# Eight residual layers on four turns: two written lanes in place of seventeen paired steps

## The chip, the cores and the metric

The kernel runs on one core of a Trainium2 chip. The metric is the device time of one launch in microseconds (us); three runs of the kernel before gave 1859.57, 1866.73 and 1870.88 us, and their median is 1866.73 us. Times inside a launch come from one profiled execution, read by the hardware profiler, and count from its first instruction.

## The reference, cut to what matters

`x` is 8 sequences of 256 rows with 128 features, `ctx` has the same shape. Eight layers follow each other, each adding to `x` with a learned gate; each reads the layer norm of the whole row:

```python
x = x + tanh(g_xattn[0]) * cross_attention0(layernorm(x), ctx)   # 16 heads of 8, relu on q, k, v
x = x + tanh(g_ffn[0])   * top2_of_8_selu_experts(layernorm(x))  # 128 -> 512 -> 128, every expert computed
x = x + tanh(g_xattn[1]) * cross_attention1(layernorm(x), ctx)   # 16 heads of 8, adj and mask added to scores
x = x + tanh(g_ffn[1])   * bitlinear_mlp(layernorm(x))           # quantised 128 -> 512 -> 128
x = x + tanh(g_xattn[2]) * cross_attention2(layernorm(x), ctx)   # 16 heads of 8, one mask for all
x = x + tanh(g_ffn[2])   * top2_of_8_silu_experts(layernorm(x))  # 128 -> 256 -> 128, low-rank parts merged
x = x + tanh(g_xattn[3]) * single_head_attention3(layernorm(x), ctx)
x = x + tanh(g_ffn[3])   * per_head_top2_of_16_experts(layernorm(x))
return x
```

## The kernel before, in words

The 2,048 rows are cut into four turns `i` of two sequences, 512 rows as four tiles of 128 partitions. A turn goes through eight jobs: attention `a` = 0 to 3 and expert layer `n` = 0 to 3, in turn. These notes call them att0 to att3 and f0 to f3, with the turn behind, as in att1(2). Each job depends on the one before it of its own turn through `x`: the last operation is `add_to_x` (L1258), then `statistics` (L1238), a power of -0.5 on POOL (`root`, L355), `normal` (L1249), the transposes of `norm_T` on PE (L533) and a copy to `xT` on ACT (L984). We call this run of operations the tail of a job.

A job of att0 to att2 has a head and 36 slots. In the head the queries are projected, split in three bf16 parts on DVE (`query_parts`, L1272) and laid out by twelve DMAs of SP (L1732); the keys are treated likewise on POOL (`key_parts`, `key_stack`, L390 and L400), one attention ahead. In the slots PE forms scores for the maxima (L590, L595), DVE takes maxima (L1324), PE forms scores again for the exponential (L622), ACT takes it (L1055), and PE multiplies by the values (L641). att1 adds its mask and adj in one of two ways: on the turns of even number DVE adds them while taking maxima (L1321, "own bias"), on the others PE adds them by products with an identity (L590). att3 is one head and short. f0 has 36 hidden chunks (L792) and output products (L776) with weights in a ring of three buffers. f2 has 16 pairs of chunks (L887, L889, L877), f1 few products (L830, L854) and much small work on DVE, f3 64 first products (L932) and 64 second ones (L943) with gates that POOL brings from DRAM (L456).

The order on each engine is written out by hand. Every job is a generator that yields a due time, a plain number, ahead of each piece; `play` (L65) merges the generators that it is given by these numbers, once, while the program is built. On the chip no clock is looked at: each engine runs its instructions in the merged order, and each waits for semaphores. `steps` (L52) makes 17 steps of at most one attention and one expert job, and `play` is called for one step after the other, so that on each engine all of a step's instructions stand ahead of all of the next step's. Turns go in pairs 0, 1 and 2, 3. The steps are, attention first: att0(0) alone; att0(1) with f0(0); att1(0) with f0(1); att1(1) with f1(0); att2(0) with f1(1); att2(1) with f2(0); att3(0) with f2(1); att3(1) with f3(0); att0(2) with f3(1); then the same for turns 2 and 3, and f3(3) alone. Queries of att2 are projected and split at the end of f1 of the same turn (`qf_ahead`).

## Time and profile before

| | us |
|---|---|
| median of three runs | 1866.73 |
| span of the profiled execution, first to last instruction | 1863.5 |
| PE busy in it | 1343.2 |
| DVE busy | 994.2 |
| ACT busy | 756.8 |
| POOL busy | 389.9 |
| mean granted TensorE clock, as a share of full | 0.830 |

The profile gives no time of that execution beside its span, which is 3.2 us under the median of the runs. Busy time is the sum of the spans of an engine's instructions; a weight load (PEld) overlaps a product (PE). The span falls into setup, to about 62 us, and the 17 steps. A step's end can be read from the last `x` that it writes.

### The profile page before, as it was taken

Reading aid. Unit: us, or ns where it says so; the run is one execution under the profiler, and the core shown is the slowest. Engines: PE = TensorE matmul, PEld = TensorE weight load, DVE = VectorE, ACT = ScalarE, POOL = GpSimd, SP = SyncE. Lnnn points to the kernel's source line nnn. Section 1 sums busy time; section 2 is a strip of 40 time slices with the busy share of each in tenths; the row PEclk is TensorE's granted clock in tenths of the full one; section 3 lists DMA queues with packets and bytes.
Section 4 is the critical chain, followed back from the end, with each engine's and each line's share of the span. In section 5 each row is a group of like instructions: output and inputs, shape, how many; then the busy total and the mean of one; then the engine's idle time right before and its main releaser. Section 6 shows DMA issues by size and latency. Waiting matters only on the chain.

```text
span 1863.5 us, 21139 instructions
## 1 busy us (share of the span) xinstructions
PE 1343.2 (72%) x7708; PEld 662.2 (36%) x7708; DVE 994.2 (53%) x2496; ACT 756.8 (41%) x1106; POOL 389.9 (21%) x456
## 2 busy tenths in 40 slices
PE   3458978765767897858576797876565789785756
PEld 2324545441223444521212455444122344452111
DVE  2446548657774534452643663765676453445342
ACT  0035634521414162246367563453142416224635
POOL 4424010222111000024324401021202100001524
PEclk9878988887659897968679998898675989796959
DMA  8203122121022100012422312210102110002221
GB/s 259 67 18 66 43 53 53 55 52 18 9 26 24 13 1 1 1 43 80 65 63 52 68 47 51 52 58 18 17 4 32 22 15 2 1 1 46 68 67 58
DMA packets 49223, 78.57 MB, mean 42 GB/s; under 512 B 15056, under 2 KB 34273, under 8 KB 48497
## 3 DMA queue, kind: packets, MB, share of 16 engines
q0 software_dynamic: 18752, 34.69, 8.3%
q1 hardware_dynamic: 25616, 25.25, 6.9%
q10 hardware_dynamic: 4752, 17.30, 3.2%
q8 instruction: 61, 1.00, 0.2%
q14 instruction: 42, 0.34, 0.1%
HBM read 52.63 MB, written 2.10 MB: 29 GB/s over the span
## 4 chain that ended last, share of the span: by engine, by line
PE 49%; DVE 23%; ACT 9%; issue 8%; DMA 5%; POOL 3%; SPq 2%; ACTq 0%; POOLq 0%; DVEq 0%
PE ps L776 7%; DVE nm L1324 5%; PE ps L641 4%; PE ps L792 4%; PE ps L887 4%; PE ps L943 3%; PE ps L877 3%; PE ps L889 3%; PE ps L932 3%; PE ps L590 2%; PE ps L595 2%; ACT hT L1177 2%; DVE xn L1254 2%; DVE acc L1465 2%; PE ps L622 2%
## 5 line engine op out<-in xcount | busy, mean ns | idle before, releaser
L1324 DVE TENSOR_REDUCE nm<-ps 128x4 f32<-128x1024 f32 x160 | 192.1, 1222 | 84.6 <-PE ps L595 83.9
L1177 ACT ACTIVATE hT<-ps,w_l_b 128x512 f32<-128x512 f32 x256 | 158.8, 684 | 105.2 <-PE ps L932 102.8
L776 PEld LDWEIGHTS ps<-l_ring,hT 128*128 128x128 f32 x1152 | 160.1, 212 | 101.0 <-issue 100.5
L776 PE MATMUL ps<-l_ring,hT 128*128 128x128 f32 x1152 | 165.2, 298 | 41.2 <-DVE acc L1465 34.1
L360 POOL TENSOR_TENSOR rstd<-vare,mhalf 128x4 f32<-128x4 f32 x40 | 40.7, 1019 | 692.1 <-DVE vare L1247 607.8
L1535 DVE SCALAR_TENSOR_TENSOR hT<-ex,rl 128x512 f32<-128x512 f32 x144 | 111.5, 785 | 132.9 <-ACT rl L1107 117.1
L792 PE MATMUL ps<-xT,l_ring 128*128 128x512 f32 x288 | 169.6, 680 | 17.7 <-DMA l_ring<-in_l_wio 9.6
L932 PE MATMUL ps<-ex,w1s 96*128 96x512 bf16 x256 | 105.1, 453 | 63.9 <-ACT hT L1177 44.2
L1055 ACT ACTIVATE pT<-ps 128x1024 f32<-128x1024 f32 x128 | 128.4, 1027 | 47.5 <-PE ps L622 46.3
L641 PE MATMUL ps<-pT,vA 128*32 128x256 f32 x1536 | 117.9, 432 | 39.9 <-ACT oT L1033 32.1
L408 POOL DMA_DIRECT2D kS<-kp x144 | 80.9, 570 | 309.4 <-PE ps L622 309.1
L1106 ACT ACTIVATE ex<-ps,l_exp_bias 128x512 f32<-128x512 f32 x144 | 98.7, 685 | 111.4 <-PE ps L792 110.7
L1670 DVE SCALAR_TENSOR_TENSOR rl<-ps,w_l_b,gate 128x512 f32<-128x512 f32 x64 | 48.0, 750 | 171.5 <-PE ps L943 149.1
L595 PE MATMUL ps<-kS,qS 48*128 48x256 bf16 x768 | 87.3, 317 | 37.4 <-DVE nm L1324 11.9
L1055 ACT ACTIVATE pT<-pT 128x1024 f32<-128x1024 f32 x64 | 67.6, 1057 | 103.2 <-DVE pT L1346 102.9
L1154 ACT ACTIVATE ex<-ps,w_l_bias 128x512 f32<-128x512 f32 x64 | 44.0, 687 | 160.2 <-PE ps L887 159.7
L1107 ACT ACTIVATE rl<-ps,w_l_bi 128x512 f32<-128x512 f32 x144 | 98.5, 684 | 0.0
L622 PE MATMUL ps<-qS,kS 50*128 50x256 bf16 x768 | 79.7, 293 | 21.3 <-ACT pT L1055 10.9
L943 PE MATMUL ps<-hT,w_l_w 128*32 128x512 f32 x512 | 82.3, 720 | 16.2 <-DVE rl L1670 13.5
L1600 DVE SCALAR_TENSOR_TENSOR hT<-ps,w_l_bias,ex 128x512 f32<-128x512 f32 x64 | 47.9, 749 | 83.8 <-PE ps L889 74.2
L537 PE MATMUL ps<-w_ident,xn 128*128 128x128 f32 x112 | 27.3, 389 | 88.2 <-DVE xn L1254 88.2
L887 PE MATMUL ps<-xT,w_l_w 128*128 128x512 f32 x128 | 77.5, 690 | 17.3 <-DVE hT L1600 17.3
(269 smaller groups left out, 2168.2 us busy)
## 6 DMA issues: line engine op xcount, KB each, us to landing
l_ring<-in_l_wio ACTq DMA_DIRECT2D x33, 512.0 KB, 3.6
gate<-f_gate_rows POOLq DMA_DIRECT2D x64, 256.0 KB, 3.6
kS<-kp POOLq DMA_DIRECT2D x144, 64.0 KB, 4.0
qS<-qp SPq DMA_DIRECT2D x144, 64.0 KB
w_l_w<-in_l_w SPq DMA_DIRECT2D x3, 1024.0 KB
ex<-gate POOLq DMA_DIRECT2D x24, 128.0 KB, 4.5
pT<-in_l_wo SPq DMA_DIRECT2D x1, 2048.0 KB
m<-in_mask_k POOLq DMA_DIRECT2D x4, 512.0 KB, 5.0
```

What stands on the lines that cost most here:

```text
L595: last = pe.matmul(bank(sl + g)[:, qt * S:(qt + 1) * S], qS[row:row + KS, j, at:at + P], kS[row:row + KS, j, b * S:(b + 1) * S], start=not ...
L622: last = pe.matmul(bank(sl + g)[:, kt * S:(kt + 1) * S], kS[row:row + KX, j, at:at + P], qS[row:row + KX, j, b * S:(b + 1) * S], start=not ...
L641: last = pe.matmul(ps[32 * g:32 * g + VW, 4, w % 2 * S:(w % 2 + 1) * S], vA[:, 2 * b + kt, 2 * HP * jj + g, :], pT[:, (2 * w + g // HP) % ...
L776: last = pe.matmul(bank(7)[:, t * P:(t + 1) * P], hT[:, e % 2, fc, t * P:(t + 1) * P], wo[:, fc * P:(fc + 1) * P], start=fc == 0, stop=fc ...
L792: pe.matmul(bank(5 + n % 2), ring[:, k % RING, 0, fc * P:(fc + 1) * P], xT[s][:], start=True, stop=True).then_inc(sem("f0_in"), 1)
L887: pe.matmul(bank(5), W["l2_w1"][:, e, hc * P:(hc + 1) * P], xT[s][:], start=True, stop=True)\
L932: pe.matmul(bank(5 + n % 2), w1s[:, ep * P:(ep + 1) * P], st3[0:KS3, 4 * a + h, :], start=True, stop=True).then_inc(sem("f3_in"), 1)
L943: last = pe.matmul(ps[32 * h:32 * h + 32, 7, :], W["l3_w2"][:, k % NEP, :], hid3[:, (4 * k + h) % 8, :], start=True, stop=True)
L1055: act.activation(pT[:, v % NPB, :], scores, ACT.Exp).then_inc(sem("p_ready"), 1)
L1177: act.activation(hid3[:, n % 8, :], bank(5 + n % 2), ACT.Gelu, bias=W["l3_b1"][:, ep:ep + 1])\
L1324: ins = dve.tensor_reduce(nm[:, 2 * b:2 * b + 2, :, j].rearrange("p t g -> p g t"), ps[:, sl:sl + 2, :].rearrange("p g (t k) -> p g t k", ...
L1535: dve.scalar_tensor_tensor(hT[:, e % 2, fc, :], ex[:, n % 4, :], ALPHA, rl[:, n % 4, :], ALU.min, ALU.add).then_inc(sem("f0_h"), 1)
```

## The change

Four turns are in flight at once. There are no steps any more: `lane` strings the jobs of one kind together, each shifted by a written start, and each engine calls `play` once with two lanes, all sixteen attentions and all sixteen expert layers. Both lanes take all four turns of a layer before the next layer (`jobs_of`). `plan` gives the starts: an attention starts when the attention ahead of it has had its written length and the expert layer it depends on too, an expert job when the expert lane is free and its attention is over. With the written lengths (`ATT_US`, `FFN_US`), in the same written units, the starts come out as:

| job | turn 0 | turn 1 | turn 2 | turn 3 | length |
|---|---|---|---|---|---|
| att0 | 0 | 98 | 196 | 294 | 98 |
| f0 | 98 | 218 | 338 | 458 | 120 |
| att1 | 392 | 495 | 598 | 701 | 103 |
| f1 | 578 | 644 | 710 | 804 | 66 |
| att2 | 804 | 907 | 1010 | 1113 | 103 |
| f2 | 907 | 1013 | 1119 | 1225 | 106 |
| att3 | 1216 | 1256 | 1296 | 1336 | 40 |
| f3 | 1331 | 1419 | 1507 | 1595 | 88 |

The last number is 1595 + 88 = 1683. The rest follows from it: `x`, `xT` and `cT` have four buffers each, `x` is loaded into its place for all turns ahead of the first job and the ACT copy into it is gone, `xn`, the statistics and the semaphores of the tail go by lane, own bias is used for turns 0 and 1, the projection of att2's queries moves from the end of f1 to att2's own head, the two masks have a buffer each and are loaded one turn ahead, and `cr`, `gate3` and `qp3` share memory with tiles that are idle in those phases. The instructions of the jobs are otherwise the same, and slots within an attention have other written distances.

```diff
-def steps(turns):
-
-    order = []
-    for p in range(turns // 2):
-        i, j = 2 * p, 2 * p + 1
-        order.append(((i, 0), (i - 1, 3) if p else None))
-        for n in range(4):
-            order.append(((j, n), (i, n)))
-            if n < 3:
-                order.append(((i, n + 1), (j, n)))
-    return order + [(None, (turns - 1, 3))]
+def jobs_of(turns):
+
+    return [(i, a) for a in range(4) for i in range(turns)]
+
+
+ATT_US = (98.0, 103.0, 103.0, 40.0)
+FFN_US = (120.0, 66.0, 106.0, 88.0)
+
+
+def plan(turns):
+
+    att, ffn, att_free, ffn_free = {}, {}, 0.0, 0.0
+    for i, a in jobs_of(turns):
+        att[i, a] = max(att_free, ffn[i, a - 1] + FFN_US[a - 1] if a else 0.0)
+        att_free = att[i, a] + ATT_US[a]
+        ffn[i, a] = max(ffn_free, att_free)
+        ffn_free = ffn[i, a] + FFN_US[a]
+    return att, ffn
+
+
+def lane(starts, part):
+
+    for job, start in starts.items():
+        for t in part(*job):
+            yield start + t
...
-def pace(layer):
-
-    return (27.0, 1.5) if layer == 0 else (18.0, 1.3)
-
-
-def end_of(layer):
-
-    first, slot = pace(layer)
-    return first + 36 * slot
-
-
-CLASS = 8.0
-
-
-def slots_of(layer):
-
-    grouped = layer is not None and layer >= 2
-    first, slot = pace(layer)
+PACE = ((24.0, 1.65), (22.0, 1.8), (22.0, 1.8))
+OWN_BIAS = (0, 1)
+CLASS = 4.0
+CLASS_END = 42.0
+
+
+def end_of(a):
+
+    return CLASS_END if a == 3 else PACE[a][0] + 36 * PACE[a][1]
+
+
+def slots_of(a):
+
+    grouped = a == 2
+    first, slot = PACE[a]
...
-        x = [sb(f"x{s}", [P, NT, D]) for s in range(2)]
+        x = [sb(f"x{i}", [P, NT, D]) for i in range(turns)]
+        xT = [sb(f"xT{i}", [P, T]) for i in range(turns)]
+        cT = [sb(f"cT{i}", [P, T]) for i in range(turns)]
+        normed = [xT[i][:].rearrange("p (t d) -> p t d", t=NT) for i in range(turns)]
...
-        cr = sb("cr", [P, NT, D])
...
+        bfull_in = bfull[:].rearrange("p t k -> p (t k)").bitcast(i32).rearrange("p (t k) -> p t k", t=NT)
         b1q = sb("b1q", [P, 2, NT, S], bf16)
+        cr = b1q[:].rearrange("p n t k -> p (n t k)").bitcast(f32)[:, 0:T].rearrange("p (t d) -> p t d", t=NT)
...
-        gate3 = sb("gate3", [P, 4, T])
-        qp3 = gate3[:].rearrange("p n k -> p (n k)").bitcast(bf16)[:, 0:3 * T].rearrange("p (n k) -> p n k", n=3)
+        ring_flat = ring[:].rearrange("p r a f -> p (r a f)")
+        gate3 = ring_flat[:, 0:4 * T].rearrange("p (n k) -> p n k", n=4)
+        qp3 = ring_flat.bitcast(bf16)[:, 0:3 * T].rearrange("p (n k) -> p n k", n=3)
...
-            return 6 * (i // 2) + 2 * a + i % 2
+            return turns * a + i
...
+            def query_mask_in(i):
+
+                if i:
+                    pool.wait_ge(*upto("max_ready", place(i - 1, 1), 2 * NK))
+                pool.dma_start(m1[:], mq[:, i * NT:(i + 1) * NT, :]).then_inc(sem("query_mask"), 16)
+
+            def key_mask_in(i):
+
+                if i:
+                    pool.wait_ge(sem("biased"), 2 * NK * i)
+                pool.dma_start(bfull_in, mk[:, i * NT:(i + 1) * NT, :]).then_inc(sem("key_mask"), 16)
+
+            def bias(to, source, adj):
+
+                step(pool.tensor_scalar(to[:], source[:], 0.0, NEG, ALU.is_equal, ALU.mult))
                 for b in range(NB):
-                    step(pool.tensor_tensor(to[:, 2 * b:2 * b + 2, :], to[:, 2 * b:2 * b + 2, :],
-                                            (W["adj_q"], W["adj_k"])[side][:], ALU.add))
-                pool.engine_nop().then_inc(sem(("m1f_ready", "bfull_ready")[side]), 1)
+                    step(pool.tensor_tensor(to[:, 2 * b:2 * b + 2, :], to[:, 2 * b:2 * b + 2, :], adj[:], ALU.add))
 
             def query_bias(i):
 
-                if i > 1:
-                    pool.wait_ge(*upto("s1", place(i - 2, 1), 2 * NK))
-                step(pool.tensor_copy(b1q[:, 0], m1f[:]))
-                step(pool.tensor_tensor(m1f[:], m1f[:], b1q[:, 0], ALU.subtract))
-                step(pool.tensor_copy(b1q[:, 1], m1f[:]))
-                pool.engine_nop().then_inc(sem("b1q_ready"), 1)
+                pool.wait_ge(sem("query_mask"), 16 * (i + 1))
+                bias(m1f, m1, W["adj_q"])
+                pool.engine_nop().then_inc(sem("m1f_ready"), 1)
+                if i not in OWN_BIAS:
+                    step(pool.tensor_copy(b1q[:, 0], m1f[:]))
+                    step(pool.tensor_tensor(m1f[:], m1f[:], b1q[:, 0], ALU.subtract))
+                    step(pool.tensor_copy(b1q[:, 1], m1f[:]))
+                    pool.engine_nop().then_inc(sem("b1q_ready"), 1)
+
+            def key_bias(i):
+
+                pool.wait_ge(sem("key_mask"), 16 * (i + 1))
+                bias(bfull, bfull_in, W["adj_k"])
+                pool.engine_nop().then_inc(sem("bfull_ready"), 1)
...
-                if a == 1 and i % 2 == 0:
+                    key_bias(0)
+                if a == 1 and i + 1 < turns:
                     yield end - 15.0
-                    pool.wait_ge(*upto("max_ready", place(i, 1), 2 * NK))
-                    mask_in(i + 1, 0)
+                    query_mask_in(i + 1)
                     yield end - 9.0
-                    bias(i + 1, 0)
                     query_bias(i + 1)
-                    mask_in(i + 1, 1)
                 if after is not None:
                     yield end - 1.0
                     key_stack(place(*after))
+                if a == 1 and i + 1 < turns:
+                    yield end
+                    key_mask_in(i + 1)
                 yield end + 8.0
-                root(i)
+                root(0)
+                if a == 1 and i + 1 < turns:
+                    yield end + 10.0
+                    key_bias(i + 1)
...
-            for at, ff in order:
-                play(attention(*at) if at else None, experts(*ff) if ff else None)
+            play(lane(att_at, attention), lane(ffn_at, experts))
...
-                if a < 2:
-                    pe.wait_ge(*of("xT_ready", i, 7, n_T(LN_OF_ATT[a])))
-                    pe.matmul(bank(3), W[L + "wq"][:], xT[s][:], start=True, stop=True).then_inc(sem("q_ps"), 1)
-                for t in range(NT):
-                    last = pe.matmul(bank(1)[:, t * P:(t + 1) * P], cT[s][:, t * P:(t + 1) * P], W[L + "wv"][:],
+                pe.wait_ge(*of("xT_ready", i, n_T(LN_OF_ATT[a])))
+                pe.matmul(bank(3), W[L + "wq"][:], xT[i][:], start=True, stop=True).then_inc(sem("q_ps"), 1)
...
-                yield OVER[1] + 5.0
-                pe.wait_ge(*of("xT_ready", i, 7, n_T(LN_OF_ATT[2])))
-                pe.matmul(bank(5), W["l2_wq"][:], xT[i % 2][:], start=True, stop=True).then_inc(sem("q_ps"), 1)
...
-                    act.wait_ge(sem(f"x_loaded_{s}"), 16 * (i // 2 + 1))
-                    act.wait_ge(sem(f"x_free_{s}"), i // 2 + 1)
-                    act.activation(x[s][:], xn[s][:], ACT.Copy).then_inc(sem(f"x_copied_{s}"), 1)
...
-                yield OVER[1] + 7.0
-                query_parts(place(i, 2), qf_ahead, ex[:, 1, :])
...
-            x_in(0)
-            x_in(1)
+            for i in range(turns):
+                x_in(i)
...
```

Three places on the PE queue show how instructions moved. In all of them a row is one instruction, or equal ones in a row. The first is the border between two steps of the kernel before, att1(0) with f0(1) and att1(1) with f1(0): L694 is the last product of the attention, L808 of f0, L537 a tail's transposes, L572 to L555 the head of the next attention, L822 the start of f1.

```order
L776 MATMUL ps<-l0_ring,hT 128x128 x8
L803 MATMUL ps<-w_ident,gw 8x128 x4
L808 MATMUL ps<-l0_exp_bo,y 128x128 x4
L537 MATMUL ps<-w_ident,xn1 128x128 x4
L572 MATMUL ps<-xT1,w_l1_wq 128x512
L574 MATMUL ps<-w_l1_wv,cT1 128x128 x4
L555 MATMUL ps<-cT0,w_l2_wk 128x512
L822 MATMUL ps<-ident_b,gates 128x128 x4
L830 MATMUL ps<-w1q,gates 128x512 x4
```

There the end of one lane's job, the end of the other's and both heads stand together. In the changed kernel the end of f0(3) is this (L811 and L816 are f0's last products, L553 its transposes, and L610, L637, L656 and L620 are scores, values and maxima of att1(1)):

```order
L811 MATMUL ps<-w_ident,gw 8x128 x4
L610 MATMUL ps<-kS,qS 128x256 x4
L816 MATMUL ps<-l0_exp_bo,y 128x128 x4
L637 MATMUL ps<-qS,kS 128x256 x4
L656 MATMUL ps<-pT,vA 32x256 x8
L637 MATMUL ps<-qS,kS 128x256 x4
L620 MATMUL ps<-ident_b,nmp 32x128 x2
L553 MATMUL ps<-w_ident,xn1 128x128 x4
L637 MATMUL ps<-qS,kS 128x256 x4
L656 MATMUL ps<-pT,vA 32x256 x8
```

An attention's slots now stand between the pieces of the expert tail, and behind its transposes. The third place is the end of f3(2) and the start of f3(3) in the changed kernel:

```order
L948 MATMUL ps<-hT,w_l3_w2 32x512 x8
L970 MATMUL ps<-w_l3_fo,rl 128x128 x8
L921 MATMUL ps<-xT3,w_l3_wm 128x512
L925 MATMUL ps<-w_l3_emb,acc 128x128 x4
L937 MATMUL ps<-ex,w1s 128x512 x8
```

Nothing of an attention stands here. In the kernel before f3(0) and f3(2) had att3 beside them, f3(1) had att0(2), and f3(3) nothing.

## Rows read from the trace of the kernel before

**Rows 1.** The page: header and busy us of the engines.
```profile
span 1863.5 us, 21139 instructions
PE 1343.2 (72%) x7708; PEld 662.2 (36%) x7708; DVE 994.2 (53%) x2496; ACT 756.8 (41%) x1106; POOL 389.9 (21%) x456
```

**Rows 2.** Windows by step: stretch, length, busy us of each engine, clock, DMA.
```profile
core 0: us, PE busy (x) PEld busy (x) DVE busy (x) ACT busy (x) POOL busy (x), PEclk, DMA share, GB/s
62.00:132.00 70.00, 35.62 (x298) 14.92 (x298) 29.36 (x38) 21.39 (x27) 21.33 (x33) 0.78 0.19 40
132.00:262.00 130.00, 107.31 (x672) 66.31 (x672) 74.32 (x164) 65.16 (x99) 29.74 (x28) 0.89 0.26 59
262.00:411.00 149.00, 111.53 (x676) 68.00 (x676) 96.57 (x281) 64.39 (x97) 26.16 (x26) 0.88 0.20 51
411.00:523.00 112.00, 69.10 (x415) 28.24 (x415) 73.94 (x119) 32.14 (x45) 20.88 (x23) 0.67 0.15 19
523.00:603.00 80.00, 57.77 (x408) 20.43 (x408) 50.01 (x96) 30.46 (x43) 14.26 (x20) 0.77 0.13 17
603.00:718.00 115.00, 96.87 (x580) 49.60 (x580) 54.08 (x130) 42.26 (x50) 2.04 (x2) 0.90 0.06 7
718.00:796.00 78.00, 62.49 (x264) 36.67 (x264) 35.44 (x111) 21.80 (x36) 2.01 (x2) 0.89 0.00 1
796.00:902.00 106.00, 75.03 (x280) 25.64 (x280) 42.83 (x167) 52.10 (x85) 43.33 (x55) 0.70 0.23 60
902.00:1032.00 130.00, 85.67 (x522) 29.32 (x522) 62.19 (x189) 75.72 (x103) 43.45 (x55) 0.78 0.27 60
1032.00:1150.00 118.00, 100.27 (x668) 62.55 (x668) 71.59 (x151) 64.45 (x98) 28.34 (x26) 0.96 0.28 65
...
1683.00:1779.00 96.00, 66.75 (x275) 23.49 (x276) 42.81 (x168) 51.17 (x84) 33.36 (x39) 0.77 0.21 55
1779.00:1863.50 84.50, 52.43 (x222) 13.25 (x222) 29.93 (x130) 43.33 (x68) 31.34 (x37) 0.76 0.25 69
```

**Rows 3.** Windows inside and around three kinds of step, columns as in rows 2.
```profile
142.00:252.00 110.00, 93.43 (x616) 55.62 (x614) 64.66 (x120) 62.05 (x94) 25.51 (x23) 0.95 0.25 57
272.00:401.00 129.00, 100.37 (x610) 58.79 (x610) 87.78 (x247) 62.61 (x94) 24.11 (x24) 0.89 0.22 54
1040.00:1140.00 100.00, 86.45 (x609) 52.14 (x607) 61.60 (x112) 58.70 (x88) 25.48 (x23) 0.99 0.27 61
```

**Rows 4.** Windows at both borders of step 6 and between them.
```profile
603.00:613.00 10.00, 5.27 (x21) 4.63 (x22) 3.17 (x19) 0.60 (x1) 1.03 (x1) 0.54 0.57 65
613.00:708.00 95.00, 85.98 (x526) 40.29 (x525) 44.37 (x90) 40.68 (x47) 0.00 (x0) 0.95 0.01 2
708.00:718.00 10.00, 5.63 (x36) 4.67 (x34) 6.54 (x22) 0.98 (x2) 1.01 (x1) 0.84 0.00 1
```

**Rows 5.** Chain of waits, in time: start us, us, what. The tail of f2(0).
```profile
717.10 0.76 DVE x L1261
721.67 1.12 PE ps L537 x4
```

**Rows 6.** Chain of waits at the head of att1(1): DMAs of the queries.
```profile
424.63 0.65 SPq L1732
431.92 6.66 DMA qS<-qp
```

**Rows 7.** Timeline of DVE: the end of att3(0).
```profile
769.24 0.75 DVE L1261 SCALAR_TENSOR_TENSOR x<-oT,tg,x 128x512 f32<-128x512 f32 x1
```

**Rows 8.** Chain of waits: f3(3) alone, its first product and its last operation.
```profile
1778.85 1.14 PE ps L916 x2
1860.14 0.75 DVE x L1261
```

**Rows 9.** Waits of PE: us in total, times, longest us.
```profile
PE ps L537 <- DVE xn L1254: 88.2, 26, 7.7
```

**Rows 10.** The copy of x on ACT.
```profile
L1012 ACT ACTIVATE x<-xn x4: 621/630/643, 65.1 to 1035.7; 128x512 f32<-128x512 f32 x4
```

303 lines of the change are left out of this document (125 added, 178 removed).

## The prediction, on record ahead of the run

> **What bounds the kernel now.** I read the page first: no engine is full. PE is busy 72% of the span, DVE 53% [rows 1]. So the time is not a sum of one engine's work, and the question is where PE and DVE stand still together. Next I cut the span into its steps [rows 2]; the steps that are left out there repeat those of the first pair within 4 us. What to see: att and f0 or f2 together fill PE (107.3 of 130 us, 96.9 of 115), att1 with f1 does not (69.1 of 112), f3 alone least (52.4 of 84.5). Last I looked inside steps. In step 6, PE is busy 86.0 of the 95 us in the middle, a share of 0.905, but 10.9 of the 20 us at the two borders [rows 4]. At 0.905 those 10.9 us would take 12, so a border of this kind costs 8 us. What stands there is both lanes' tails at once: from the last write of x to the transposes 4.6 us pass [rows 5], and no slots of the next attention can be ahead of them. Sixteen steps have such a border, some 128 us in all: that is what can be had.
>
> **The work of each job.** The same job in different company gives PE time by subtraction [rows 2], in us: f3 52.4; att3 66.8 - 52.4 = 14.4; f2 62.5 - 14.4 = 48.1; att2 96.9 - 48.1 = 48.8; f1 57.8 - 48.8 = 9.0; att1 with PE's bias 69.1 - 9.0 = 60.1; att0 35.6; f0 the mean of 107.3 and 100.3 less 35.6 = 68.2; att1 with own bias 111.5 - 68.2 = 43.3. Mixed clocks make each uncertain by a few us. The same way DVE gives f3 29.9, att3 12.9, f2 22.5, att2 31.6, f1 18.4.
>
> **The change, phase by phase.** I cut the written plan where the company changes, count jobs in each piece by written starts and lengths, and price the piece by the same company in the old kernel without its border.
>
> - Setup and att0(0) alone: as before, 132 us. Two more x loads on SP and the lost ACT copies (four of 0.63 us [rows 10], ACT has room) count nothing.
> - A, written 98 to 392: three att0 and 294/120 = 2.45 f0. PE: 3 x 35.6 + 2.45 x 68.2 = 274 us. Mid-step shares of this company are 93.4/110 = 0.849 and 86.5/100 = 0.865 [rows 3]; 274/0.857 = **320 us**.
> - B, 392 to 598: two att1 with own bias, 1.55 f0, 0.3 f1. PE: 86.6 + 105.7 + 2.7 = 195 us, at the mid-step share 100.4/129 = 0.778 [rows 3]: **251 us**.
> - C, 598 to 907: two att1 with 2.7 f1, then att2 with one f1. Neither engine is full here; the attention is a chain, so I price by steps [rows 2]: 2 x 112, less a border of 8 each, plus the DVE work of 0.35 more f1 for each, 2 x 6.5; att2 with f1 80. The queries of att2 are no longer ahead: its head gets back SP's issues and the landing, 12 x 0.65 + 6.66 = 14.5 us at most, 0 at least if keys are later [rows 6]; I take 5, as f1 runs meanwhile. Together 208 + 13 + 85 = **306 us**.
> - D, 907 to 1216: three att2 and 2.92 f2. PE 3 x 48.8 + 2.92 x 48.1 = 287 us at 0.905 [rows 4] is 317, and 5 for three longer heads that f2 mostly covers: **322 us**.
> - E, 1216 to 1376: four att3, one after the other, beside 1.08 f2 and 0.51 f3. PE needs 136 us, but an att3 is a chain: from the end of f2(0) to the end of att3(0) 52.1 us [rows 5, 7]. Four follow each other: **208 us**, against 160 written. At least 136/0.905 = 150.
> - F, the rest: 3.49 f3 alone. One is 1860.90 - 1778.85 = 82.05 us from its first product to the end of its last operation [rows 8]: **286 us**, and 3 for the store. Before, two f3 had att3 beside them and one had att0; now that cover is gone, and f3's 30 us of missing PE work each time stay empty.
>
> Sum: 132 + 320 + 251 + 306 + 322 + 208 + 286 + 3 = 1828 us against a span of 1863.5, 35 us less. So of the 128 us of borders about 90 are given back by the lone f3 and the row of att3. The median of the runs lies 3.2 us over the profiled span; for the median I say **1831 us**.
>
> POOL has the same work at other places and is busy 21% [rows 1]; in att1 the mask's sums stand ahead of `key_stack`, as they did. What I cost at nothing there is hidden as long as its queue does not wait: if it does, the next attention's head is late.
>
> **A rule against the change.** PE already waits for normalised rows at its transposes, 88.2 us in 26 waits, the longest 7.7 [rows 9]; that is a queue in which a wait holds everything behind it. The Trainium skill, Perfetto Trace Analysis, section Tensor Engine Instruction, says that ACT, DVE and GpSimd are strict first-in first-out and that PE only draws weight loads forward. By that rule a tail put between an attention's slots stops the attention too, and rows 9 agree. The sum takes borders as gained; with the rule in force everywhere it would be the first rival's.
>
> **The rivals.**
>
> 1. *Stalls in place of borders, slower.* The merged order is fixed, the speeds are not. If the expert lane comes to its tail later than written, PE's transposes and DVE's `normal` wait with attention slots behind them, and each of the tails costs the other lane what a border did. Then the steps' full lengths hold [rows 2]: A 2.45 x 124 + 0.55 x 70 = 343; B 1.55 x 150 + 0.45 x 112 = 283; C 224 + 80 + 20 for 0.7 f1 = 324; D 2.92 x 115 + 0.08 x 70 = 341; E 208, F 286. With 132 and 3: **1920 us**. For it: a tail's 4.6 us are 1 to 3 written slots, and an expert job that is 1.3 times slower than written beside an attention that is not makes all of them late. Against it: in the second place of the order two or three pieces of attention stand between the last product and the transposes. It decides once a tail stops PE for more than about 4 us, half a border. 0.22.
> 2. *The written times hold, much faster.* Setup 62 + 1683 + 3 = **1748 us**. PE would need 274 of 294 us in A, a share of 0.93, above each mid-step share here (0.905), unless denser work lifts the clock: the granted share is 0.95 and 0.99 inside att0 with f0, 0.67 in att1 with f1 [rows 2, 3]. 0.12. The Trainium skill, TensorE: Matmul & The Clock Gate, Part 1, has the array at 2.4 GHz once it has been busy and at half of that when it idles; by it fewer borders mean more time at the upper level, and the clock of 0.54 at one border against 0.95 behind it [rows 4] agrees.
> 3. *Gains and losses cancel.* Half of the borders' gain in A to D goes to waits: each phase lies between its two sums, 1828 and 1920, and a quarter to a half of the way is 1850 to 1875 us. 0.18. That the order doesn't change as told is excluded: the three places show it.
>
> My forecast has the rest, 0.48.
>
> **How the numbers follow.** The time is that of the likeliest case, 1831 us, its own range 1790 to 1850 (E between 170 and 216, the share in A and B 0.03 either way, att2's heads 0 to 14.5 us each). The whole range reaches from the faster rival to short of the slower one's end, 1745 to 1910 us; it leaves out about 1 in 10 on either side. A measurement of this kernel tells 1% from no change, 18.7 us about 1866.7. Faster by over 1%, under 1848: 0.12, 0.43 of my case and 0.03 of the third, 0.58. Within 1%: 0.18. Slower by over 1%, above 1885: 0.24, the first rival and a little of the third.
>
> **What will show it.** Right: PE's share near 0.86 in the stretch of att0 with f0; no stretch of 10 us at half busy when an expert job ends; the last 286 us with f3 alone at a PE share of 0.63 and 82 us from one last write of x to the next; att3's ends 52 us apart. Wrong: PE waits at the transposes well above 88 us in total (first rival); a phase D shorter than 317 or E under 180 (second); DVE waiting for POOL's power at tails, behind `key_stack`, which no term holds.

## The result, and the profile after

The changed kernel took **1880.66 us** (median of 4 runs, 1877.3 to 1892.69) against 1866.15 us of the kernel before on the same chip: a ratio of **1.011, interval 1.0061 to 1.016**. It is slower by about 1%, where I forecast 1831 us and a gain. The time is inside the stated range, but the change went the other way.

First the page of the changed kernel (share of the span in brackets, instructions behind x):

```profile
span 1881.7 us, 21112 instructions
PE 1332.0 (71%) x7708; PEld 660.0 (35%) x7708; DVE 980.9 (52%) x2496; ACT 749.4 (40%) x1094; POOL 388.6 (21%) x456
```

Beside [rows 1]: PE is busy 11.2 us less, but stands still 1881.7 - 1332.0 = 549.7 us instead of 520.3. The work didn't grow; idle time did, by 29 us. The mean granted clock of this execution is 0.811, against 0.830 before. Next the phases of the forecast as windows of the changed kernel (columns as in rows 2; the phases are start, A, B, C in two pieces, D, E, F):

```profile
62.00:133.00 71.00, 35.88 (x300) 14.92 (x298) 28.10 (x44) 20.98 (x26) 21.69 (x33) 0.67 0.21 41
133.00:467.00 334.00, 269.49 (x1787) 158.64 (x1788) 193.09 (x432) 175.49 (x260) 55.32 (x64) 0.89 0.23 52
467.00:733.00 266.00, 197.12 (x1223) 120.38 (x1222) 178.93 (x530) 109.10 (x158) 53.40 (x53) 0.80 0.21 45
733.00:966.00 233.00, 129.52 (x856) 55.74 (x856) 158.02 (x260) 78.11 (x110) 57.72 (x56) 0.69 0.10 19
966.00:1054.00 88.00, 58.48 (x408) 21.13 (x408) 49.53 (x97) 30.40 (x43) 14.37 (x20) 0.79 0.12 19
1054.00:1408.00 354.00, 293.66 (x1746) 147.79 (x1746) 164.98 (x383) 120.58 (x147) 25.62 (x37) 0.90 0.08 12
1408.00:1587.00 179.00, 130.50 (x481) 69.72 (x481) 82.31 (x312) 56.93 (x102) 17.95 (x24) 0.73 0.07 17
1587.00:1881.70 294.70, 190.96 (x823) 50.39 (x823) 104.58 (x418) 156.12 (x248) 114.27 (x132) 0.77 0.23 66
```

| phase | forecast us | measured us | PE work forecast, measured | PE share forecast, measured |
|---|---|---|---|---|
| start | 132 | 133 | | |
| A: att0 with f0 | 320 | 334 | 274, 269.5 | 0.857, 0.807 |
| B: att1 with f0 | 251 | 266 | 195, 197.1 | 0.778, 0.741 |
| C: f1 | 306 | 321 | priced by steps | |
| D: att2 with f2 | 322 | 354 | 287, 293.7 | 0.905, 0.830 |
| E: att3 | 208 | 179 | 136, 130.5 | |
| F and store | 289 | 295 | 183, 191.0 | |

What this shows: the amount of PE work was forecast within 5% in each phase that was priced by it (all but C). The **share** of the time that PE works was not: over a whole phase it stayed below the share in the middle of the old steps.

The windows at one end in D, between att2(1) and att2(2) of the changed kernel, show where it is lost:

```profile
1182.00:1277.00 95.00, 84.39 (x514) 39.28 (x512) 45.13 (x97) 37.21 (x45) 5.80 (x8) 0.96 0.07 11
1277.00:1287.00 10.00, 7.17 (x44) 5.44 (x44) 1.47 (x3) 0.81 (x2) 4.45 (x9) 0.63 0.38 66
1287.00:1297.00 10.00, 2.85 (x10) 1.94 (x10) 7.07 (x29) 1.19 (x2) 2.06 (x2) 0.50 0.00 1
```

That is the old border of [rows 4] again: 0.888 in the middle, 10.0 us busy of the 20 at the end (10.9 of 20 before). The timeline of DVE shows what stands there, the last writes of x of both lanes (start us, length us):

```profile
1165.38 0.74 DVE L1248 SCALAR_TENSOR_TENSOR x<-ps,tg,x 128x512 f32<-128x512 f32 x1
1170.54 0.75 DVE L1248 SCALAR_TENSOR_TENSOR x<-oT,tg,x 128x512 f32<-128x512 f32 x1
1287.87 0.75 DVE L1248 SCALAR_TENSOR_TENSOR x<-oT,tg,x 128x512 f32<-128x512 f32 x1
1288.66 0.75 DVE L1248 SCALAR_TENSOR_TENSOR x<-ps,tg,x 128x512 f32<-128x512 f32 x1
1407.24 0.75 DVE L1248 SCALAR_TENSOR_TENSOR x<-oT,tg,x 128x512 f32<-128x512 f32 x1
1411.73 0.74 DVE L1248 SCALAR_TENSOR_TENSOR x<-ps,tg,x 128x512 f32<-128x512 f32 x1
```

`x<-oT` is an att2, `x<-ps` an f2. The two lanes end within 0.8 to 5.2 us of each other three times running. The plan does little to separate them: the written lengths are 103 and 106.

In A the lanes' ends do lie apart, and the idle time is still there. Three windows: the end of the head of att0(2), a stretch of slots behind it, and the tail of f0(1):

```profile
274.00:284.00 10.00, 1.39 (x5) 0.66 (x6) 1.53 (x2) 0.01 (x1) 1.76 (x2) 0.60 0.40 48
284.00:352.00 68.00, 64.24 (x440) 35.42 (x439) 43.66 (x85) 45.64 (x67) 0.00 (x0) 0.96 0.13 40
385.00:395.00 10.00, 2.02 (x16) 1.47 (x16) 7.79 (x19) 0.59 (x1) 4.48 (x5) 0.69 0.68 111
```

Between its stops PE is busier than I forecast, 64.24 of 68 us or 0.945 against 0.857, but it now stops at two places, for most of 10 us each. The first of them, on PE and on SP's queue (in brackets the idle time before):

```profile
271.64 1.06 PE L800 MATMUL ps<-xT,l_ring 128*128 128x512 f32 x1
282.61 0.61 PE L610 MATMUL ps<-kS,qS 48*128 48x256 bf16 x4 [9.91 <-issue]
283.15 1.22 PE L800 MATMUL ps<-xT,l_ring 128*128 128x512 f32 x1
268.65 7.90 SPq L1712 DMA_DIRECT2D qS<-qp  x12
```

The first scores of att0(2) (L610) stand ahead of f0's next hidden chunk (L800) in the order. They need the queries, whose twelve DMAs are issued from 268.65 to 276.55; PE idles 9.91 us, and f0's product follows 0.54 us behind the start of the scores. So the end of a **head**, not of a tail, stops both lanes here. By the Trainium skill, Perfetto Trace Analysis, Tensor Engine Instruction, only weight loads are drawn forward on PE; this row agrees. The waits of PE (us in all, times, longest):

```profile
PE ps L553 <- DVE xn L1242: 83.6, 19, 9.9
PE ps L610 <- issue: 20.4, 5, 9.9
```

The transposes (L553) wait 83.6 us in all, about as long as the 88.2 of [rows 9]; the waits are fewer, 19 for 26, and the longest is 9.9 us instead of 7.7.

### The profile page after: what moved, and what is told of

It reads as the page before. It is cut to its first block and busy times, and to the rows that moved or that the text cites. A ratio compares the mean times of both kernels' runs of the same rounds, so it can differ in the third digit from the quotient of the medians.

```text
span 1881.7 us, 21112 instructions
## 1 busy us (share of the span) xinstructions
PE 1332.0 (71%) x7708; PEld 660.0 (35%) x7708; DVE 980.9 (52%) x2496; ACT 749.4 (40%) x1094; POOL 388.6 (21%) x456
## 5 line engine op out<-in xcount | busy, mean ns | idle before, releaser
L784 PEld LDWEIGHTS ps<-l_ring,hT 128*128 128x128 f32 x1152 | 154.3, 205 | 85.8 <-issue 85.6
L784 PE MATMUL ps<-l_ring,hT 128*128 128x128 f32 x1152 | 159.5, 291 | 29.9 <-DVE acc L1451 21.5
L800 PE MATMUL ps<-xT,l_ring 128*128 128x512 f32 x288 | 168.1, 676 | 3.1 <-DMA l_ring<-in_l_wio 1.7
L1521 DVE SCALAR_TENSOR_TENSOR hT<-ex,rl 128x512 f32<-128x512 f32 x144 | 103.2, 720 | 118.2 <-ACT rl L1101 86.3
L656 PE MATMUL ps<-pT,vA 128*32 128x256 f32 x1536 | 121.6, 444 | 44.0 <-ACT oT L1032 31.2
L1653 DVE SCALAR_TENSOR_TENSOR rl<-ps,w_l_b,l_ring 128x512 f32<-128x512 f32 x64 | 48.0, 751 | 166.5 <-PE ps L948 139.8
L610 PE MATMUL ps<-kS,qS 48*128 48x256 bf16 x768 | 85.3, 313 | 58.3 <-issue 20.4
L637 PE MATMUL ps<-qS,kS 50*128 50x256 bf16 x768 | 82.2, 305 | 19.0 <-DVE pT L1333 7.2
L937 PEld LDWEIGHTS ps<-ex,w1s 96*128 96x128 bf16 x256 | 20.5, 99 | 207.0 <-ACT hT L1168 140.1
L1333 DVE TENSOR_TENSOR pT<-ps,bfull 128x1024 f32<-128x1024 f32 x64 | 77.1, 1219 | 28.9 <-PE ps L637 28.6
```

The source lines that it names most:

```text
L610: last = pe.matmul(bank(sl + g)[:, qt * S:(qt + 1) * S], qS[row:row + KS, j, at:at + P], kS[row:row + KS, j, b * S:(b + 1) * S], start=not ...
L656: last = pe.matmul(ps[32 * g:32 * g + VW, 4, w % 2 * S:(w % 2 + 1) * S], vA[:, 2 * b + kt, 2 * HP * jj + g, :], pT[:, (2 * w + g // HP) % ...
L784: last = pe.matmul(bank(7)[:, t * P:(t + 1) * P], hT[:, e % 2, fc, t * P:(t + 1) * P], wo[:, fc * P:(fc + 1) * P], start=fc == 0, stop=fc ...
L800: pe.matmul(bank(5 + n % 2), ring[:, k % RING, 0, fc * P:(fc + 1) * P], xT[i][:], start=True, stop=True).then_inc(sem("f0_in"), 1)
L937: pe.matmul(bank(5 + n % 2), w1s[:, ep * P:(ep + 1) * P], st3[0:KS3, 4 * a + h, :], start=True, stop=True).then_inc(sem("f3_in"), 1)
L1521: dve.scalar_tensor_tensor(hT[:, e % 2, fc, :], ex[:, n % 4, :], ALPHA, rl[:, n % 4, :], ALU.min, ALU.add).then_inc(sem("f0_h"), 1)
```

## The experiments

All ratios are against the kernel before, measured again beside each group of runs, with their 95% intervals. A difference in us between two versions is the difference of their ratios times the kernel before's time, about 1865 us; with these intervals it is uncertain by some 10 us. A head's length is read from two timelines: from the last write of x of the attention before (DVE) to the first scores (PE).

### 1. The order without the lanes

The four turns in phases stay, with their buffers and written slots, but both lanes are merged step by step, an attention and the expert job one behind.

```diff
-            play(lane(att_at, attention), lane(ffn_at, experts))
+            in_steps(attention, experts)     # play() once for each pair of jobs
```

> The changed kernel with its new order of jobs (layer by layer over four turns) but merged step by step again: 17 steps of one attention and the expert job one behind it, each step's instructions ahead of the next step's on every engine. Theory 'order' (the new company of jobs gives back what it wins, and lanes win about nothing): the old steps' lengths in the new order give 132 + 3 x 124 + 150 + 3 x 112 + 80 + 3 x 115 + 78 + 3 x 101 + 82 + 3 = 1881 us, so the same as the changed kernel, 1870 to 1895. Theory 'lanes win borders' (what the prediction said, with the loss somewhere else): the steps bring 16 borders of 8 us back, 1940 to 2010. Theory 'lanes lose by stalls': steps are faster than lanes, 1830 to 1860.

Measured: 1847.37 us, **0.9911 (0.9875 to 0.9946)**: faster than both kernels, and the best complete version of this study. The time lies in the range of the third theory, 'lanes lose by stalls'. So the change is two things: the new order, with all that came with it (buffers, own bias, pace), gives 0.9%, and the lanes cost 2.0%. It also beats the 1881 us that the first theory added up from old steps: by the last writes of x, att1 with f1 takes 100 to 105 us here instead of 112, and att3 with f3 takes 97, 89 and 88 us instead of 101. The page of this run, the window of D, and the end of its last att2:

```profile
span 1848.2 us, 21116 instructions
PE 1323.9 (72%) x7708; PEld 657.6 (36%) x7708; DVE 984.7 (53%) x2496; ACT 746.0 (40%) x1090; POOL 387.8 (21%) x456
1054.00:1410.00 356.00, 291.76 (x1770) 145.96 (x1770) 169.86 (x399) 118.33 (x146) 30.34 (x45) 0.94 0.09 14
1410.02 0.75 DVE L1248 SCALAR_TENSOR_TENSOR x<-oT,tg,x 128x512 f32<-128x512 f32 x1
```

The steps reach the end of att2 with f2 at 1410.0 us, the lanes at 1411.7 (above): up to there the lanes gain **nothing**, in spite of taking borders apart in A and B; att0(0) even ended 3 us earlier in the lanes, at 131.9 against 135.2. From there the steps need 434.7 us to their last write of x (1844.7), the lanes 466.5 (1878.2): in these two executions the whole loss of the lanes lies behind 1410 us. What follows takes these two findings one by one.

### 2. The loss behind 1410 us: att3 written too short

With 40 written for att3, four stand beside the last f2, and all four f3 are left alone. In the changed kernel:

```profile
1456.67 0.75 DVE L1248 SCALAR_TENSOR_TENSOR x<-oT,tg,x 128x512 f32<-128x512 f32 x1
1498.97 0.75 DVE L1248 SCALAR_TENSOR_TENSOR x<-oT,tg,x 128x512 f32<-128x512 f32 x1
1534.30 0.75 DVE L1248 SCALAR_TENSOR_TENSOR x<-oT,tg,x 128x512 f32<-128x512 f32 x1
1586.74 1.39 DVE L1248 SCALAR_TENSOR_TENSOR x<-oT,tg,x 128x512 f32<-128x512 f32 x1
1710.97 0.75 DVE L1248 SCALAR_TENSOR_TENSOR x<-y,tg,x 128x512 f32<-128x512 f32 x1
1793.51 0.75 DVE L1248 SCALAR_TENSOR_TENSOR x<-y,tg,x 128x512 f32<-128x512 f32 x1
```

The four att3 (`x<-oT`) end 35 to 52 us apart, and then f3(1) and f3(2) (`x<-y`) end 82.5 us apart with nothing beside them. The experiment spreads the att3 over the f3:

```diff
-ATT_US = (98.0, 103.0, 103.0, 40.0)
+ATT_US = (98.0, 103.0, 103.0, 88.0)
```

> The changed kernel with att3 written 88 units long instead of 40, so that one att3 stands beside the last f2 and one beside each of the first three f3, in lanes. Up to the end of f2(2) and att2(3) the lanes (1411 us) and the steps of the first experiment (1410 us) are level; behind it the lanes take 466 us and the steps 435. Theory 'bunched att3' (four att3 in a row slow the last f2 and leave three f3 alone): this kernel wins 25 to 33 us on the changed one, 1847 to 1857. Rival 'lanes stall in the last layers whatever stands there': 1870 to 1885.

Measured: 1863.83 us, **1.0016 (0.998 to 1.0051)**, between the two ranges. The windows from the last f2 or att2 of the third layer to the last write of x, first of the changed kernel, then of the steps of experiment 1, then of this run:

```profile
1411.70:1878.20 466.50, 321.46 (x1304) 120.11 (x1304) 183.73 (x717) 213.06 (x348) 131.21 (x154) 0.75 0.17 47
1410.00:1844.70 434.70, 309.25 (x1301) 119.84 (x1300) 187.47 (x715) 215.81 (x350) 131.41 (x154) 0.80 0.19 51
1418.50:1861.70 443.20, 304.76 (x1304) 112.01 (x1304) 181.37 (x717) 207.26 (x344) 131.21 (x154) 0.80 0.18 50
```

This run needs 443.2 us behind its last f2 of D, 23 less than the changed kernel and 9 more than the steps. So in these traces att3's written length explains most of the 32 us lost there. By the medians it gives back 0.9% of the 2.0%, a little under half. The windows also show what kind of time comes back: for the same number of products PE is busy 16.7 us less (321.46 against 304.76) at a granted clock of 0.80 instead of 0.75, and idle only 6.6 us less. The bunched att3 thus cost more in PE's own time than in waits. Of the 32 us between lanes and steps, 12 are busy time and 20 idle time.

### 3. No gain ahead of 1410 us: taking the ends apart moves the wait

If the coinciding ends of D are the cause there, an offset of the f2 lane must help:

```diff
-        ffn[i, a] = max(ffn_free, att_free)
+        ffn[i, a] = max(ffn_free, att_free + (30.0 if a == 2 else 0.0))
-ATT_US = (98.0, 103.0, 103.0, 40.0)
+ATT_US = (98.0, 103.0, 103.0, 57.0)
```

> The changed kernel with each f2 written to start 30 units behind its att2 at least, and att3 written 57 long instead of 40 (its own tail is 56 long). Theory 'borders coincide in the third layer' (f2 and att2 end within 6 us of each other in the changed kernel, so nothing of a border was won there): an att2 takes 107 to 111 us instead of 118 in the stretch of att2 with f2, in all 25 to 30 us; the later start of the lone f3 gives up to 30 back, so the total stays 1865 to 1890 us. Rival 'work bound': att2 stays at 116 to 119 us each and the total is 1895 to 1915.

Measured: 1886.86 us, **1.0131 (1.0102 to 1.0159)**, not told apart from the changed kernel. The edit did part the ends, though by less than the written 30: the last write of each f2 comes 13 to 19 us behind that of its att2 (the first pair is shown here). A wait of PE's, 1.6 us in all in the changed kernel, has grown to 29.4:

```profile
1176.45 0.75 DVE L1248 SCALAR_TENSOR_TENSOR x<-oT,tg,x 128x512 f32<-128x512 f32 x1
1189.69 0.75 DVE L1248 SCALAR_TENSOR_TENSOR x<-ps,tg,x 128x512 f32<-128x512 f32 x1
PE ps L605 <- DMA qS<-qp: 29.4, 3, 14.0
```

The three att2 beside f2 still take 355.8 us together (1059.07 to 1414.83), as the rival had it. L605 adds the mask by an identity product ahead of an attention's scores; the wait for the queries is put there. With f2 in full course beside it, PE still stops at the head's end. The other stop is at PE's transposes behind a tail. The order may ask for them too early, so I put them four written units later.

```diff
-                yield OVER[0] + 3.0            # PE, transposes of f0's tail; f1 and f2 alike
+                yield OVER[0] + 7.0
-                yield OVER[0] + 4.0            # ACT, the copy to xT; f1 and f2 alike
+                yield OVER[0] + 8.0
```

> The changed kernel with the transposes at the end of f0, f1 and f2 on PE, and their copy on ACT, written 4 units later (7 and 8 behind the end instead of 3 and 4), so that more of the attention's slots stand ahead of them. Theory 'tails stall PE in its queue' (83.6 us of waits at the transposes, about half of them in expert tails): 30 to 40 us of waits go and 15 to 35 us of the time with them, 1845 to 1865. Rival 'another wait takes their place' (the attention's pieces that come ahead are late themselves, or both lanes' tails stand together): 1872 to 1888.

Measured: 1881.54 us, **1.0118 (1.0068 to 1.0168)**: not told apart from the changed kernel, as the rival had it. Two waits of PE in this run:

```profile
PE ps L553 <- DVE xn L1242: 58.4, 15, 7.5
PE ps L610 <- issue: 30.4, 5, 11.8
```

The transposes wait 25.2 us less and the scores 10.0 more, and the time doesn't move; the 15 to 35 us of the first theory lie outside the interval. So the waits at the transposes can be shortened without a gain. Part of the other 15 us is busy time of PE, 1339.2 us in this run against 1332.0.

Both together with the wide att3 (edits of experiment 2 and the one just shown):

> Both of the above together: att3 written 88 long and the expert lane's transposes 4 units later. If both theories hold, 1815 to 1835 us, which would be faster than the kernel before and than the steps; if only the bunched att3 counts, 1845 to 1857.

Measured: 1858.37 us, 0.9984 (0.9953 to 1.0014). It is not told apart from experiment 2 alone, and the range of both theories together, 1815 to 1835 us, is missed.

### 4. The written times of heads and slots

Three edits that give a head more written room, or slots of f0 and f2 another distance. First slots closer and heads longer:

```diff
-PACE = ((24.0, 1.65), (22.0, 1.8), (22.0, 1.8))
+PACE = ((34.0, 1.37), (34.0, 1.47), (34.0, 1.47))
```

> The changed kernel with the written head of att0 to att2 stretched from 24 or 22 to 34 units and slots drawn closer (1.37, 1.47), ends unchanged. Theory 'short heads' (PE stands at an attention's first scores for the DMAs of queries and keys, with expert pieces queued behind; a real head is 37 us, the written one 24): more expert pieces stand ahead of the first scores, each of 12 heads wins 3 to 8 us: 1790 to 1850 us. Theory 'work or slots bound': slots drawn closer beside the same expert work lose what heads win, 1870 to 1890.

Measured: 1879.35 us, 1.0091 (1.0058 to 1.0124), in the range of the second theory. Next the distances of the expert pieces:

```diff
-SLOT_0, SLOT_2 = 2.2, 4.2
+SLOT_0, SLOT_2 = 2.6, 4.7
```

> The changed kernel with the slots of f0 and f2 spread over their whole written length (2.2 to 2.6, 4.2 to 4.7 units), starts unchanged: no stretch of the expert lane without pieces. Theory 'empty lane' (in the written gaps of 19 and 12 units an attention stands alone, at PE busy about half, as at 398 to 410 us): A and B become shorter by about 8 us for each f0 and D by 3 for each f2, 1835 to 1860 us. Rival 'gaps are cheap because an attention alone runs faster than written': 1875 to 1890.

Measured: 1874.21 us, 1.0082 (1.005 to 1.0113), about a microsecond short of the rival's range. Last, wide heads with the offset of 30 and att3 at 88:

> The changed kernel with f2 written 30 units behind its att2 (as in the fourth experiment, where PE then waited 14 us twice for query DMAs), heads written 34 long, att3 88 long. Theory 'the border that the stagger saves was given to the head, and a wider head gets it back': an att2 beside f2 takes 107 to 112 us from one last write of x to the next. Rival 'the chain and the work of the pair set it, not the place of the border': 116 to 119 us again.

Measured: 1881.63 us, 1.0079 (1.0055 to 1.0104); the att2 beside f2 take 117, 114 and 112 us, against 117 to 119 in the changed kernel. None of the three moves the time by half a per cent of the changed kernel's. But the last one holds the wide att3 of experiment 2 (1.0016) too, and is 0.6% slower than that: the offset and the wide heads together take back most of what it gave. Beside att3's length, no written number that I tried helps the lanes.

Then the pace apart from the order, in both directions: the old pace in the steps of experiment 1, and the new one in the kernel before.

```diff
-PACE = ((24.0, 1.65), (22.0, 1.8), (22.0, 1.8))    # in the version of experiment 1
+PACE = ((27.0, 1.5), (18.0, 1.3), (18.0, 1.3))
```

> The steps of the first experiment (new order of jobs, merged step by step, 1847 us) with slots written as closely as in the kernel before: first 27 or 18 units, then 1.5 or 1.3 apart, in place of 24 or 22 and 1.65 or 1.8. Theory 'the new order itself wins' (an attention's x is ready long ahead, f0 stands beside att0 three times and att3 beside f3 three times): the time stays within 8 us, 1840 to 1855. Rival 'the new pace wins': back to 1860 or more.

```diff
-    return (27.0, 1.5) if layer == 0 else (18.0, 1.3)    # in the kernel before
+    return (24.0, 1.65) if layer == 0 else (22.0, 1.8)
```

(In the second edit the written end for att3, and for att0(0), stays at 64.8.)

> The kernel before, its seventeen steps and order of jobs untouched, with the written distances of the change alone: beside f0 first slot at 24 and 1.65 units apart (27 and 1.5 before), beside the others 22 and 1.8 (18 and 1.3 before). Theory 'the wider pace is the useful part of the change' (steps with new order and pace 0.991 of before, with close pace 1.005): 0.983 to 0.992 of before, 1828 to 1845 us, faster than both kernels. Rival 'pace only helps in the new order, where x is ready long ahead': within 0.5% of before.

Measured: 1868.6 us, 1.0052 (1.0028 to 1.0076), and 1871.33 us, 1.0049 (1.0018 to 1.008). att1(0) beside f0(3) takes 159.5 us with the old pace and 149.7 with the new one; in the old order att1 with f0 falls from 149 and 151 us to 144 and 145 (the 139 us in the expectation of the third run in section 6 are too low: they run to the end of att1 alone), but att2 with f1 rises from 80 to 88, and att0(3) with f0(2) from 119 to 128. Both rivals came true: the new order gains only together with the new pace, and the new pace alone loses 0.5% in the old order.

### 5. The head of an attention

If the head is a chain of its own that nothing covers, a microsecond added to it must show at the end. Twelve more DMAs, to a spare place in DRAM, ahead of the queries' twelve (DVE also waits for them before it writes the next queries):

```diff
+                for n, part in enumerate(X_PARTS):
+                    for g in range(HP):
+                        sp.dma_start(spare[HP * NSEG * m + HP * n + g], qp[64 * g:64 * g + 64, part, :])\
+                          .then_inc(sem("spare"), 16)
```

> The changed kernel with twelve extra DMAs of SP ahead of the twelve query DMAs in the head of each att0 to att2 (the same rows of the same tile to a spare DRAM buffer), 0.65 us of issue each, so 7.8 us more until the queries land, 12 times, 94 us in all. Theory 'an attention's own chain sets the pace of the lanes, the expert lane only fills': at least 0.6 of it shows, 1935 to 1975. Rival 'the expert lane hides a longer head' (what the prediction counted on): 1880 to 1910.

> The same twelve extra DMAs in each head, in the steps of the first experiment (1847 us without). If lanes hide a head better than steps, these lose clearly more than the lanes do, by 30 us or more; if an attention's chain is exposed in both alike, both lose the same within 15 us.

Measured: lanes 1962.99 us, **1.0513 (1.0475 to 1.0551)**; steps 1919.43 us, **1.0262 (1.0207 to 1.0317)**. The timeline of SP in the lanes' run, at one head:

```profile
282.73 7.54 SPq L1713 DMA_DIRECT2D spare_rows<-qp  x12
290.32 7.96 SPq L1718 DMA_DIRECT2D qS<-qp  x12
```

12 heads of 7.6 us are 91 us. Against their own versions the lanes lose 4.0% = 75 us, the steps 3.5% = 65 us. That is 0.8 and 0.7 of what was added. Both lose the same within the 15 us of the expectation.

The other direction: only 2 of the 12 query DMAs from the second attention on. These two kernels leave out ten parts of the queries and so don't compute the reference's result; only their times are of use.

```diff
-                for n, part in enumerate(X_PARTS):
+                for n, part in enumerate(X_PARTS if m == 0 else X_PARTS[:1]):
```

> The changed kernel, but from the second attention on only 2 of the 12 query DMAs of each head are issued; the other parts of the queries stay those of the first attention, so less is moved than the reference needs. Each head saves 10 issues of 0.65 us, 11 heads some 72 us of queue time. If the head's chain is exposed in the lanes, 0.7 to 0.8 of it shows, as it did when issues were added: 1880 less 50 to 58, 1822 to 1830 us, ratio to the kernel before 0.977 to 0.981. If another chain (the keys' DMAs, the casts on POOL or the expert work ordered ahead) ends the head, less than 20 us shows: over 1860, ratio over 0.997.

> The same edit in the version merged step by step (1847 us): only 2 of the 12 query DMAs of each later head are issued, the queries' other parts stay those of the first attention. If the head's chain is exposed there too, 0.7 of 72 us shows: 1795 to 1800 us, ratio to the kernel before 0.962 to 0.965. If another chain ends the head, less than 20 us shows: over 1827, ratio over 0.979. If lanes and steps gain alike, the head is exposed alike in both, and taking the borders apart has hidden none of it.

Measured: lanes 1841.66 us, **0.9898 (0.9853 to 0.9943)**, 39.5 us less; steps 1823.04 us, **0.9792 (0.9752 to 0.9831)**, 22 us less. Both gains are smaller than the exposed head promised. The lanes lie between the two ranges, the steps at the edge of the rival's (a ratio over 0.979). The head of att1(0) shows a part of it: SP and PE in the changed kernel, then in the run with fewer DMAs.

```profile
488.21 7.90 SPq L1712 DMA_DIRECT2D qS<-qp  x12
504.66 0.53 PE L610 MATMUL ps<-kS,qS 48*128 48x256 bf16 x4 [2.54 <-issue]
```

```profile
476.56 1.33 SPq L1712 DMA_DIRECT2D qS<-qp  x2
489.31 0.39 PE L610 MATMUL ps<-kS,qS 48*128 48x256 bf16 x4
```

From the first issue to the scores it is 16.5 us and 12.8: of 6.6 us less issuing, 3.7 shorten the head; then something else is late, which I didn't single out. Over the eleven heads behind the first one the trace gives, in us:

| version | mean head | 11 x its difference | time at the end |
|---|---|---|---|
| lanes (the change) | 32.9 | | |
| steps (experiment 1) | 32.7 | | |
| lanes, 12 DMAs more | 38.9 | +66 | +75 |
| steps, 12 DMAs more | 38.9 | +68 | +65 |
| lanes, 10 DMAs fewer | 29.2 | -41 | -39.5 |
| steps, 10 DMAs fewer | 29.0 | -41 | -22 |

**The lanes' heads are as long as the steps'**, 33 us, and PE is idle in these eleven heads for about as long in both, some 144 us in the lanes and 153 in the steps. What is added to a head arrives at the end in both, and what is taken off arrives nearly whole in the lanes and half in the steps. So an expert lane beside the head doesn't hide it, and this is where the forecast's borders were not to be had.

These runs don't separate two readings of why. Either the attention's own chain sets the pace, or the merged order does, which puts the first scores ahead of expert products on PE so that both lanes wait (the spot in A). The wide heads of section 4 put more expert pieces ahead of the first scores and gained nothing, which speaks for the chain. But their slots were drawn closer in the same edit, so this is argued and not shown.

### 6. Half of the query DMAs on another queue

A real kernel can't leave DMAs out, but it can issue them from two engines. Six of the twelve go to ACT's queue, in the steps and in the lanes; then each once more with another edit: the steps with `PACE[1] = (24.0, 1.65)`, the lanes with the edits of experiments 2 and 3 (att3 at 88, late transposes).

```diff
-                    for g in range(HP):                 # SP: both halves
+                    for g in range(1):                  # SP: the first half
+                    for n, part in enumerate(X_PARTS):  # ACT: the second one
+                        row = 64 + DH * n
+                        act.dma_start(qS[row:row + DH, :, :], qp[64:128, part, :]).then_inc(sem("q_stack"), 16)
```

> The steps of the first experiment (0.991 of before) with the twelve query DMAs of each head shared by two queues: six stay on SP, six go to ACT behind its copy of the queries. Twelve issues of 0.65 us take 7.8 us, six 3.9. When 7.8 us were added to each of twelve heads, 65 of 94 us showed in the steps, 0.7 of it. Theory 'the head's chain is exposed': taking 3.9 us off twelve times gives 0.7 x 47 = 33 us, less a few us for what ACT is held up: 1810 to 1830 us, 0.970 to 0.982 of before. Rival 'the keys' DMAs of POOL or the landing end the head, not SP's issue': 1840 to 1850.

> The same split in the changed kernel (1.011 of before). Lanes lost 0.8 of an added head; by the first theory they win 0.8 x 47 = 37 us, less a few: 1840 to 1860 us, 0.986 to 0.997 of before. By the rival 1875 to 1885.

> The thirteenth experiment with att1's slots written from 24 units on and 1.65 apart instead of 22 and 1.8. With that pace att1 with f0 took 139 us in the ninth experiment, 150 in the first. If the pace acts in that one step, 8 to 11 us less than the thirteenth; if it slows att1 with f1 as much, level with it.

> The lanes of the seventh experiment (att3 88 written units long, expert transposes 4 units later, 0.998 of before) with the split heads. If all that the lanes lack is known now (att3 bunched, heads), 0.970 to 0.985 of before and within 0.5% of the thirteenth; if lanes stall in a way not found yet, 0.8% or more behind it.

Measured: 0.9936 (0.9914 to 0.9958), 1.0182 (1.0149 to 1.0214), 0.9959 (0.9939 to 0.998) and 1.0061 (1.0027 to 1.0094). All four miss the gain of the exposed head. The steps with the split are not told apart from those without (0.9911). The lanes are 0.7% slower than the changed kernel (1.011), and 0.8% slower than the last version of section 3 (0.9984). The third run has no counterpart without the split; it is level with the first. The fourth is 1.2% behind the first, where it was to be within 0.5%: by its expectation the lanes still stall in a way that these experiments did not find. In the steps the issues at the third attention's head:

```profile
281.76 0.65 ACTq L1032 DMA_DIRECT2D qS<-qp  x1
282.44 3.73 ACTq L1032 DMA_DIRECT2D qS<-qp  x5
280.96 4.07 SPq L1728 DMA_DIRECT2D qS<-qp  x6
296.52 0.39 PE L610 MATMUL ps<-kS,qS 48*128 48x256 bf16 x4
```

They end at 286.2 instead of 287.9 us, but the first scores come at 296.5 instead of 294.8, and PE doesn't stand still ahead of them. ACT is held for 4.4 us and has the expert's activations behind them. That the hold of ACT is what eats the gain is likely, but not shown.

## Why the prediction was wrong, point by point

- **The step that failed** is the first one: "a border of this kind costs 8 us ... that is what can be had", and with it the sum's assumption that the lanes gain the borders. The price is about right, and it was not to be had. At the forecast's own shares the measured PE work leaves 19.5 us over in A (269.5/0.857 against 334), 12.6 in B and 29.5 in D: some 6 to 10 us for each border that was to go. The steps with the same order reach the end of D at 1410.0 us, the lanes at 1411.7. What stands at a border is the attention's own tail and head, and it was still exposed when expert work was placed beside it. The mid-step shares in A, B and D carry this error: they leave out the 20 us in which the tail and the start of the head stand.
- **D (322, measured 354)** has a second error. The plan gives 103 and 106 for the two lanes, with a common start at 907, so their ends nearly coincide. But experiment 4 parted them by 13 to 19 us, and the three att2 took as long as before.
- **C (306, measured 321)**: priced by steps less a border of 8 each; the 15 us are about those two borders again, which is argued from their size alone.
- **E (208, measured 179)**: the att3 end 49, 42, 35 and 52 us apart, not 52 each time. My list of signs had "E under 180" speak for the written times; it does not, since the four f3 stand behind the last f2 and then have no att3 left beside them.
- **F (286 and 3, measured 295)**: right in kind and size; the lone f3 end 82.5 to 84.7 us apart against 82 forecast. What I did not draw from it: four f3 alone are dear against f3 with att3 at 88 to 97 us a pair. Behind D the steps need 32 us less, and experiment 2 needs 23 less.
- The sum of the misses is 14 + 15 + 15 + 32 - 29 + 6 + 1 = 54 us, 1828 + 54 = 1882, the span. It is luck that the time still lies inside the range: without E's opposite miss it would be 1911 us.
- **The start, and the PE work of the phases priced by it**, were right within 5%: subtraction between windows of the old kernel prices jobs well. The clock was not in the sum; it fell from 0.830 to 0.811, and in experiment 2 PE's busy time behind D fell by 16.7 us as the clock there rose from 0.75 to 0.80.
- **The signs**: there were stretches of 10 us under half busy at expert ends (2.02 of 10 us at the tail of f0(1)), so that sign failed. DVE waiting for POOL's power at tails did not come.
- **The first rival** (stalls, 1920 us) named the transposes. They wait no more than before, and taking 25 us from them changes nothing, so waits there are not the price. Its sign was right, and stops that hold both lanes do occur, at the end of the attention's head as well as at the tail. **The third rival** (1850 to 1875) came closest in its terms, though more than half of the borders were kept; the **second** is excluded.

What stays open: whether ten DMAs fewer really return more in the lanes (39.5 us) than in the steps (22), each being uncertain by 10 to 12 us; what ends the head once the queries' issue is short; whether the chain or the merged order exposes the head; and about 1% of time between the lanes with the wide att3 and the steps, of which 9 us lie behind 1410 us in the traces.

## What to carry to other kernels

Before idle time at a border is counted as a gain, ask whose chain it is: a dependent chain (tail, projection, split, DMAs) may stay as long as it was although other work is placed beside it, as it did here. Price it by adding a known delay to it; if most of the delay shows at the end, the chain is not covered, and the idle time beside it can't be counted as gained. Here shortening it gave a half to nearly all of the difference back. And when an order is changed together with the way it is merged, measure each alone: here the order with its pace gained 0.9% and the lanes cost 2.0%.

## What the runs showed of the hardware

At one f0 tail in the changed kernel DVE's four normalising operations took 3.75 us, where four of 0.34 us in a row take about 1.1 us elsewhere, and PE waited 7.31 us. DVE, the first and last of four operations of POOL, and PE there:

```profile
391.09 3.75 DVE L1242 TENSOR_SCALAR xn<-x,mv,rstd 128x128 f32<-128x128 f32 x4 [1.12 <-POOL rstd L367]
391.01 0.61 POOL L412 CAST kp<-kf 128x512 bf16<-128x512 f32 x1
393.60 1.15 POOL L415 TENSOR_TENSOR kp<-kf,kp 128x512 bf16<-128x512 f32 x1
394.89 1.11 PE L553 MATMUL ps<-w_ident,xn 128*128 128x128 f32 x4 [7.31 <-DVE xn L1242]
```

DVE's operations end only as POOL's four do, at 394.8 us. The Trainium skill, SBUF — State Buffer, section Who interferes with whom, says that DVE's `tensor_scalar` can enter a mode with a second port that it shares with GpSimd, and that the loser then waits for the whole instruction; this row agrees. A hold of this length stands at one tail in the changed kernel and at none in experiment 1, so it is some 2.5 us of the result, not its cause. The kernel before has one of 3.34 us in its setup, and each of the three kernels has three shorter ones, in which the four operations take 1.9 to 2.1 us.
